# Selective scan of a four-layer model: decays moved to PSUM, B and C rows fetched spread from memory, part of a product moved to GpSimd

## The diff under test

The decays `dA` go to two double banks of PSUM, written there by ScalarE; VectorE clears their first columns. The rows of B and C are kept in float32 (`bcf`), stored to memory once, and from there SyncE's queue loads one row at a time, spread over all 128 partitions: each B row into one of four `bsb` buffers (ScalarE's copy and TensorE's selecting matmul for B are gone), and the C rows of the six states in `POOLC` into two `csb` buffers. GpSimd multiplies those six states by C, three states behind its own `dBu`; VectorE keeps the other ten. The C rows for VectorE have one PSUM bank in place of two. The output projection is issued in one piece, and `add_mamba` comes at the fifth state of the next chunk. Semaphores of the two expert layers are merged, with the counts shifted.

```diff
+POOLC = (0, 2, 5, 7, 10, 12)
-        dA = [sb(f"dA{k}", [P, 2, 2, L])[:, :, :, :] for k in (0, 1)] + [
-            lent[:, k * 2 * CH:(k + 1) * 2 * CH].rearrange("p (h b l) -> p h b l", h=2, b=2) for k in (0, 1)]
+        dA = [pairs[k][:, :, :].rearrange("p h (b l) -> p h b l", b=2) for k in (0, 1)]
+        csb = [lent[:, k * CH:(k + 1) * CH] for k in (0, 1)]
...
+            for c in range(NC):
+                sp.wait_ge(s("bcf"), c + 1)
+                sp.dma_start(bc_d[:, ts(c, CH)], bcf[:, ts(c, CH)]).then_inc(s("bc_out"), 16)
+            sp.wait_ge(s("bc_out"), 16 * NC)
+            sp.wait_ge(s("gates"), 1)
+            with sp.Fori(0, NC) as c:
+                for n in range(NS):
+                    sp.wait_ge(s("dBu"), c * NS + (n - 3 + CREDIT))
+                    sp.dma_start(bsb[n % 4], bc_d[n:n + 1, ts(c, CH)].to_broadcast([P, CH])).then_inc(s(f"b_in{n % 4}"), 16)
+                    if n in POOLC:
+                        i = both(n)[1]
+                        sp.wait_ge(s("hcp"), c * PC + (i - 1 + CREDIT))
+                        sp.dma_start(csb[i % 2], bc_d[NS + n:NS + n + 1, ts(c, CH)].to_broadcast([P, CH])).then_inc(s(f"c_in{i % 2}"), 16)
...
+            def pool_c(c, n):
+                pool.wait_ge(s(f"c_in{both(n)[1] % 2}"), c * (16 * PC // 2) + 16 * (both(n)[1] // 2 + 1))
+                pool.wait_ge(s("scan"), c * NS + (n + 1 + CREDIT))
+                pool.wait_ge(s("hsum"), c * 2 * NS + (2 * n - 6 + CREDIT))
+                nc.gpsimd.tensor_tensor(hc[n % 4], hs[n % 4], csb[both(n)[1] % 2].unsqueeze(1).to_broadcast([P, 2, CH]),
+                                        ALU.mult).then_inc(s("hcp"), 1)
             with pool.Fori(0, NC) as c:
                 for n in range(NS):
-                    pool.wait_ge(s("bsb"), c * NS + (n + 1 + CREDIT))
+                    pool.wait_ge(s(f"b_in{n % 4}"), c * (16 * NS // 4) + 16 * (n // 4 + 1))
                     pool.wait_ge(s("scan"), c * NS + (n - 3 + CREDIT))
                     nc.gpsimd.tensor_tensor(dBu[n % 4], u[:, :, ts(c, CH)], bsb[n % 4].unsqueeze(1).to_broadcast([P, 2, CH]),
                                             ALU.mult).then_inc(s("dBu"), 1)
+                    if n - 3 in POOLC:
+                        pool_c(c, n - 3)
...
+                act.wait_ge(s("scan"), c * NS + (n - 1 + CREDIT))
+                for h in range(2):
+                    nc.scalar.activation(
+                        dA[n % 2][:, h, :, 1:L], dlt[:, h, ts(c, CH)].rearrange("p (b l) -> p b l", b=2)[:, :, 1:L],
+                        ACT.Exp, scale=aneg[:, h * NS + n:h * NS + n + 1]).then_inc(s("dA"), 1)
...
-                times_c(c, d, n)
+                if n not in POOLC:
+                    times_c(c, d, n)
...
-            def b_row(c, d, n):
-                pe.wait_ge(s("bsb"), c * NS + (NS * d + n - 1 + CREDIT))
-                mm(pb[n % 2][:, :], pick[:, n, :], bc[:, chunk(c, d)], start=True, stop=True).then_inc(s("bbp"), 1)
```

More of the change, by code:

```diff
@@ L23 @@
 GT = 4
-LEAD = 4
+POOLC = (0, 2, 5, 7, 10, 12)
+OUT_AT = 3
 HEAD = 8
@@ L38, with both @@
 O_W2, O_B2, O_B1, O_GB = F, 2 * F, 2 * F + 1, 2 * F + 1 + FC
+def both(q):
+    whole, n = divmod(q, NS)
+    pool = whole * len(POOLC) + sum(k < n for k in POOLC)
+    return q - pool, pool
 class Steps:
@@ L80, in s @@
             return sems[name]
+        pairs = [ctx.enter_context(nc.psum_tensor(f"pb{k}", [P, 2, CH], fp32)) for k in range(4)]
+        pb = [pairs[k // 2][:, k % 2, :] for k in range(8)]
         x = sb("x", [P, T])
@@ L153, in build @@
         rden = sb("rden", [P, 4 * QUADS, 2])
-        pairs = [ctx.enter_context(nc.psum_tensor(f"pb{k}", [P, 2, CH], fp32)) for k in range(2)]
-        pb = [pairs[k // 2][:, k % 2, :] for k in range(4)] + [
-            ctx.enter_context(nc.psum_tensor(f"pb{k}", [P, CH], fp32)) for k in range(4, 8)]
         xs_d = [dram(f"xs{k}", (MT * ET, D)) for k in (0, 1)]
         ys_d = [dram(f"ys{k}", (MT * ET, D)) for k in (0, 1)]
+        bc_d = dram("bc_rows", (2 * NS, T))
         qk_d = dram("qk_parts", (2, KR // HD, HD, H, T), bf16)
@@ L174, in build @@
         bcr = [scr[DTR:DTR + 2 * NS, k, :] for k in (0, 1)]
+        bcf = hT[64:96, :, :].rearrange("p b l -> p (b l)")
         bmid = [scr[DTR:DTR + 2 * NS, 2 + k, 0:CH // 2].bitcast(bf16) for k in (0, 1)]
@@ L233, in build @@
         ALL_W = 16 * len(W_LOADS)
-        CONSTS, LATE_CONSTS = 7, 9
+        CONSTS, LATE_CONSTS = 7, 5
         CREDITED = {
[L239 to L242, removed]
+            "Activation": "ys_out0 ys_out1 ys_out2 ys_out3 ys_out4 ln2_hT  ln0_hT f0_h2T f1_h2T t_h1",
+            "DVE": "scan hc yg x_a t_ys t_ytT",
+            "PE": "hsum outp t_yp",
+            "Pool": "dBu hcp",
         }
@@ L252, in apart, with wait_hc @@
             eng.sem_inc(s("apart"), 1)
+        DC, PC = both(NS)
+        def wait_hc(eng, c, q):
+            if q % NS in POOLC:
+                eng.wait_ge(s("hcp"), c * PC + (both(q)[1] + 1 + CREDIT))
+            else:
+                eng.wait_ge(s("hc"), c * DC + (both(q)[0] + 1 + CREDIT))
         block = ctx.enter_context(nc.Block())
@@ L296, in experts @@
                         t = i * NB + m
-                        sp.wait_ge(s(f"f{k}_ytT"), t - NB + 1 + CREDIT)
+                        sp.wait_ge(s("t_ytT"), t + (k * MT - NB + 1 + CREDIT))
                         load_weights(t, m)
@@ L396, in _ @@
             nc.gpsimd.memset(big[:, 6 * T:6 * T + MT * P], 0.0).then_inc(s("zeroed"), 1)
-            for k in range(4):
-                nc.gpsimd.memset(dA[k][:, :, :, 0:1], 0.0).then_inc(s("late_consts"), 1)
             nc.gpsimd.memset(pick[:, :, :], 0.0).then_inc(s("pool_step"), 1)
@@ L449, in _ @@
             pool.wait_ge(s("u"), NC)
+            def pool_c(c, n):
+                pool.wait_ge(s(f"c_in{both(n)[1] % 2}"), c * (16 * PC // 2) + 16 * (both(n)[1] // 2 + 1))
+                pool.wait_ge(s("scan"), c * NS + (n + 1 + CREDIT))
+                pool.wait_ge(s("hsum"), c * 2 * NS + (2 * n - 6 + CREDIT))
+                apart(pool)
+                nc.gpsimd.tensor_tensor(hc[n % 4], hs[n % 4], csb[both(n)[1] % 2].unsqueeze(1).to_broadcast([P, 2, CH]),
+                                        ALU.mult).then_inc(s("hcp"), 1)
             with pool.Fori(0, NC) as c:
                 for n in range(NS):
-                    pool.wait_ge(s("bsb"), c * NS + (n + 1 + CREDIT))
+                    pool.wait_ge(s(f"b_in{n % 4}"), c * (16 * NS // 4) + 16 * (n // 4 + 1))
                     pool.wait_ge(s("scan"), c * NS + (n - 3 + CREDIT))
@@ L620, in _ @@
                 nc.scalar.activation(drs[c % 2], pb[6 + c % 2][0:DTR, :], ACT.Copy).then_inc(s("drs"), 1)
-                nc.scalar.activation(bc[64:96, ts(c, CH)], pb[6 + c % 2][64:96, :], ACT.Copy).then_inc(s("bc0"), 1)
+                nc.scalar.activation(bc[64:96, ts(c, CH)], pb[6 + c % 2][64:96, :], ACT.Copy)
+                nc.scalar.activation(bcf[:, ts(c, CH)], pb[6 + c % 2][64:96, :], ACT.Copy).then_inc(s("bcf"), 1)
                 mod_rows(0, (2 * c, 2 * c + 1))
@@ L650, in _, with decay @@
             act.wait_ge(s("dlt"), 2 * NC)
+            act.wait_ge(s("dA_edge"), 1)
+            def decay(c, n):
+                act.wait_ge(s("scan"), c * NS + (n - 1 + CREDIT))
+                for h in range(2):
+                    apart(act)
+                    nc.scalar.activation(
+                        dA[n % 2][:, h, :, 1:L], dlt[:, h, ts(c, CH)].rearrange("p (b l) -> p b l", b=2)[:, :, 1:L],
+                        ACT.Exp, scale=aneg[:, h * NS + n:h * NS + n + 1]).then_inc(s("dA"), 1)
             with act.Fori(0, NC) as c:
                 for n in range(NS):
[L653 to L661, removed]
+                    decay(c, n)
             def router(k):
@@ L674, in tile @@
                     if not first:
-                        act.wait_ge(s(f"f{k}_yp"), t - NB + 1 + CREDIT)
+                        act.wait_ge(s("t_yp"), t + (k * MT - NB + 1 + CREDIT))
                     act.wait_ge(s(f"tile_in{m}"), i * 32 + (32 + 32 * k * (MT // NB)))
                     for f in range(FC):
-                        act.wait_ge(s(f"f{k}_hid"), t * 2 + f // 2 + 1)
+                        act.wait_ge(s("t_hid"), t * 2 + (k * MT * 2 + f // 2 + 1))
                         nc.scalar.activation(h1[m][:, f, :], pb[1 + f // 2][:, (f % 2) * ET:(f % 2 + 1) * ET], func,
-                                             bias=blob[m][:, O_B1 + f:O_B1 + f + 1]).then_inc(s(f"f{k}_h1"), 1)
+                                             bias=blob[m][:, O_B1 + f:O_B1 + f + 1]).then_inc(s("t_h1"), 1)
                 def store(t, m):
-                    act.wait_ge(s(f"f{k}_ys"), t + 1 + CREDIT)
+                    act.wait_ge(s("t_ys"), t + (k * MT + 1 + CREDIT))
                     act.dma_start(ys_d[k][ds(t * ET, ET), :].rearrange("(q p) d -> p q d", p=P),
@@ L840, in bc_parts @@
                 t = ts(c, CH)
```

(80 more changed lines are left out.)

## What the kernel has to compute

```python
delta_p = delta @ adj
deltaA = jnp.exp(jnp.einsum('bld,dn->bldn', delta_p, A))          # A = -exp(A_log)
dBu = jnp.einsum('bld,bln,bld->bldn', delta_p, Bmat, xi)
def step(h, inputs):
    dA_t, dBu_t, C_t = inputs
    h = dA_t * h + dBu_t
    y_t = jnp.einsum('bdn,bn->bd', h, C_t)
    return (h, y_t)
_, ys = jax.lax.scan(step, h0, ...)                                # then + xi * D, * silu(res), @ out_proj_w
```

## Baseline

| what | value |
|---|---|
| median of the timed runs | 851.38 us |
| profiled execution / its span | 854.07 us / 852.3 us |
| busy over the span: TensorE, VectorE, ScalarE, GpSimd | 544.2, 596.0, 340.3, 443.6 us |
| first scan starts, last scan starts (timeline) | 101.05, 383.60 us |
| 166 to 235 us, busy of 69.00: TensorE, VectorE, ScalarE, GpSimd | 44.47, 68.86, 28.94, 62.67 us |
| the same stretch: granted TensorE clock | 0.90 |
| largest waits from 105 to 370 us: ScalarE for the spread B row | 136.6 us in 57 waits |
| GpSimd for ScalarE's copy of the B row | 20.8 us in 5 waits |

### One profiled run, no edit

How to read it: one execution, slowest core, us unless ns; L and a number is a source line. 1 busy time by engine, 2 the same in 40 slices (tenths; PEclk the granted TensorE clock), 3 DMA queues, 4 the chain that set the end, 5 groups by cost and what they waited for, 6 DMA issues and landing times.

```text
span 852.3 us, 8730 instructions
## 1 busy us (share of the span) xinstructions
PE 544.2 (64%) x2508; PEld 296.3 (35%) x2508; DVE 596.0 (70%) x799; ACT 340.3 (40%) x614; POOL 443.6 (52%) x254
## 2 busy tenths in 40 slices
PE   1797357666667667566636993553898885049950
PEld 1333022223223223223415882321444435028840
DVE  7898499999999999996961332865788827402322
ACT  0788443434344344320322441321677763114420
POOL 9008899999797797972479203750000005420015
PEclk9998677999898789887566997665999995559985
DMA  8200000000000000000131751398235000415713
GB/s 242 88 1 0 0 0 2 0 0 0 0 0 0 0 0 0 1 0 0 40 127 52 203 161 53 109 175 195 40 48 69 2 2 0 152 52 155 212 46 90
DMA packets 58003, 49.39 MB, mean 58 GB/s; under 512 B 6064, under 2 KB 52592, under 8 KB 57968
## 3 DMA queue, kind: packets, MB, share of 16 engines
q1 hardware_dynamic: 47760, 40.83, 19.3%
q0 software_dynamic: 2048, 4.20, 1.6%
q10 hardware_dynamic: 8160, 3.93, 1.6%
HBM read 31.51 MB, written 17.30 MB: 57 GB/s over the span
## 4 chain that ended last, share of the span: by engine, by line
DVE 37%; PE 28%; issue 14%; POOL 9%; DMA 4%; ACT 4%; SPq 2%; DVEq 1%; POOLq 0%; ACTq 0%
DVE scr L885 10%; DVE hT L885 9%; PE pb L1387 7%; PE pb L1395 6%; POOL xs L486 3%; PE pb L1492 3%; DVE xn L808 3%; PE pb L1478 3%; DVE big L834 2%; POOL big L496 2%; PE pb L1311 2%; DVE big L814 2%; DVE stats L796 1%; ACT scr L759 1%; PE pb L1378 1%
## 5 line engine op out<-in xcount | busy, mean ns | idle before, releaser
L455 POOL TENSOR_TENSOR modrow<-big,scr 128x1024 f32<-128x1024 f32 x32 | 129.9, 4075 | 20.8 <-ACT scr L655 20.8
L455 POOL TENSOR_TENSOR scr<-big,scr 128x1024 f32<-128x1024 f32 x32 | 121.8, 3821 | 9.3 <-DVE scr L885 7.0
L885 DVE TENSOR_TENSOR_SCAN scr<-dA,scr 128x1024 f32<-128x1024 f32 x32 | 108.1, 3381 | 4.2 <-POOL scr L455 4.2
L885 DVE TENSOR_TENSOR_SCAN hT<-modrow 128x1024 f32<-128x1024 f32 x32 | 104.2, 3256 | 0.0
L496 POOL DMA_INDIRECT big<-ys,posi x32 | 31.0, 970 | 131.1 <-DMA ys<-big 122.0
L679 ACT ACTIVATE scr<-pb,big 128x256 f32<-128x256 f32 x120 | 50.2, 471 | 119.0 <-PE pb L1387 118.5
L655 ACT ACTIVATE scr<-pb 128x512 f32<-128x512 f32 x64 | 38.2, 596 | 145.0 <-PE pb L1298 145.0
L1141 DVE TENSOR_REDUCE mx<-pb 128x4 f32<-128x1024 f32 x64 | 77.0, 1216 | 24.3 <-PE pb L1461 23.2
L1302 PE MATMUL pb<-bc,pick 128*128 (+1 forms) x64 | 27.7, 432 | 96.4 <-DVE scr L893 62.1
L759 ACT ACTIVATE scr<-pb 128x512 f32<-128x512 f32 x128 | 71.2, 591 | 36.7 <-PE pb L1478 35.3
L1311 PE MATMUL pb<-scr,ident 128*128 128x512 f32 x128 | 73.3, 699 | 0.0
(11 more groups left out here) (205 smaller groups left out, 1077.6 us busy)
## 6 DMA issues: line engine op xcount, KB each, us to landing
big<-in_blob SPq DMA_DIRECT2D x30, 515.5 KB, 3.8
big<-qk_parts SPq DMA_DIRECT2D x32, 192.0 KB, 5.4
xs<-big SPq DMA_DIRECT2D x4, 960.0 KB, 8.8
big<-xs SPq DMA_DIRECT2D x30, 128.0 KB, 3.6
ys<-big ACTq DMA_DIRECT2D x30, 128.0 KB, 3.6
qk_parts<-scr SPq DMA_DIRECT2D x8, 384.0 KB, 7.6
qk_parts<-scr SPq DMA_DIRECT2D x8, 256.0 KB, 7.7
x<-in_x SPq DMA_DIRECT2D x4, 256.0 KB, 5.6
```

The lines of the kernel that those rows point to most:

```text
L455: nc.gpsimd.tensor_tensor(dBu[n % 4], u[:, :, ts(c, CH)], bsb[n % 4].unsqueeze(1).to_broadcast([P, 2, CH]), ALU.mult).then_inc(s("dBu"), 1)
L885: V.tensor_tensor_scan(hs[n % 4].rearrange("p h t -> p (h t)"), dA[n % 4][:, :, :, :].rearrange("p h b l -> p (h b l)"), dBu[n % 4].rearra ...
```

## Measured

The kernel now needs 7.9% less time.

| | before | after |
|---|---|---|
| median of the timed runs, same chip | 852.11 us (849.89 to 854.21) | 784.18 us (782.09 to 788.13) |
| ratio, 95% interval | | 0.9209 [0.9165, 0.9253] |
| span of the profiled execution | 852.3 us | 782.0 us |
| first scan starts | 101.05 us | 104.33 us |
| first statistics of the next layer (end of the scan stage) | 397.69 us | 328.99 us |

The changed kernel is 7.9% faster. Of the 70.3 us between the two profiled spans 68.7 us are there at the end of the scan stage (397.69 - 328.99); the stage itself is 72.0 us shorter and begins 3.3 us later. All that follows it together is 1.6 us shorter.

A forecast was written before the change was run, and what follows sets the result against it. The prediction took VectorE to bound the scan stage. Four chunks at 55 us instead of 70 give 60 to 65 us, less some 3 us at the start: 790 us predicted, range 773 to 812 us, from 852.11 us measured before.

The forecast's parts named there:

- the two engines slow each other: Scan stage before: beside each other a scan takes 3.26 us instead of 2.45, a GpSimd product 4.32 instead of 2.33.
- a decay operand in PSUM ends it: Scan stage: scans with decays from PSUM take about 2.37 us start to start, GpSimd products about 2.33 us.
- VectorE bounds the stage before: Scan stage: scan and multiplication by C fill 4.3 us per state on VectorE, about 70 us per chunk.
- The strongest way to end slower: Scan stage: PSUM decays don't free GpSimd; 22 products at 4.3 us, chunk 95 us, kernel about 950 us; slower 0.05.
- The sum per chunk: Scan stage: VectorE 52 us, GpSimd 51 us, nearly level; with waits for each other or rows, 55 us.
- The feed: B row loads: issued three to four products ahead, about two (4.7 us) behind a waiting C row; short stalls within 55 us.
- The start: Ahead of the scan: extra copies of B and C and the first loads cost some 3 us.
- TensorE stayed under the period: Scan stage: TensorE loses the B rows and stays under 55 us while its clock is mostly high.

## Looking back

### Why the prediction held, and what was off in it

The forecast was 790 us (773 to 812); measured were 784.18. The main cause of the gain is that the scan reads its decays from PSUM: with the decays alone put back into SBUF the kernel took 902.3 us, and with the scan alone reading constant tiles in SBUF, ScalarE still writing to PSUM, 900.0 us.

**That the two engines slow each other, and that a decay operand in PSUM ends it, was right.** The trace before had it in three durations: GpSimd's product 2.33 us alone and 4.32 beside scans, a scan 2.45 us past GpSimd's last product and 3.26 beside one, and a multiplication with one operand in PSUM at 1.19 us in either case. After, the scans take 2.28 us and the products 2.35, one over the other. The Trainium skill's page "SBUF — State Buffer", section "Who interferes with whom", says that a VectorE instruction with two SBUF inputs contends with a GpSimd instruction that reads SBUF, that one with at most one SBUF input (outside two-port modes) does not, that the pair of ports the two share is an exclusive lock, and that the order of issue decides who blocks. These traces agree: beside GpSimd in the steady state a scan from two SBUF operands took 3.26 to 4.4 us, one from PSUM and SBUF 2.28.

**That VectorE bounds the stage before, with a scan and a multiplication of 4.3 us, was the step that was off.** The 4.3 us were read as VectorE's own work. That work is 3.3 us per state, start to start 2.21 for the scan (214.07 to 216.28 us after) and 1.11 for the multiplication (212.96 to 214.07): with decays in PSUM and all products by C on VectorE a chunk of 16 states took 59.5 to 60.4 us, of which VectorE was busy 55.8, for 72.27 before, and the kernel 803.3. What set the period was a scan and a GpSimd product taking turns: with the decays in SBUF each ended about 2.15 us after the other's end, 4.30 us for the two. A kernel with decays in SBUF, all products by C on VectorE and B rows from memory had the same work on VectorE and took a period of 4.68 us in most of the stage, 871.2 us in all. VectorE showed 68.86 of 69.00 us busy before because a scan's recorded time includes its wait for the other engine: 3.26 us, for 2.28 when it began with GpSimd idle.

**The six products moved to GpSimd are worth 19 us, and only with the decays in PSUM.** With them on VectorE and the decays in PSUM the kernel took 803.3 us; with the six on GpSimd it took 784.2. With the decays in SBUF the same move went from 871.2 to 902.3 us (the latter in one run), since there a moved product is one more turn for scans to wait for. The strongest way to end slower that was named (each of 22 products at 4.3 us, a chunk of 95 us, 950 us in all) has the right sign for that case and is too long: a chunk took 83.0 us, since it has only 16 scans: 16 of the 22 products wait for one and take about 4.3 us, and six keep about 2.3.

**The sum per chunk was close, and two errors partly cancelled.** Forecast were 52 us of work for VectorE, 51 for GpSimd and 55 for the chunk, for 70 before. Measured between two additions into `x` are 52.6 to 52.9, for 72.27 before. In these two chunks GpSimd was busy 50.9 us each and VectorE 50.1. GpSimd's 22 products came at about 2.32 us start to start (51.0), with 1.9 us of waits for rows in the chunk from 177 to 230 us (1.16 and 0.77). VectorE's 52 took a scan as 2.37 us start to start, from one at the stage's end beside which GpSimd was at work on other tiles; it was 2.21. So a chunk gave 19.5 us where 15 were forecast, 78 us in four. Of these the stage kept 72, where 60 to 65 were forecast: it took 7.6 us beyond four such chunks before and 13.5 after (296.6 and 224.7 us in all), and the forecast had no term for that growth. The kernel gave 68 us where 61 were forecast.

**The feed was sized rightly.** B rows were expected to come late now and then behind a C row that waits for its buffer: GpSimd waited 13.2 us for rows in ten waits, 4.27 of it at the start, on loads with a median landing of 4.8 us. SyncE's queue stood 122.8 us in 22 waits for a buffer of the C rows between 99 and 325 us, and the B rows behind such a wait went out late and together: four from 192.17 us, and the first product that needed one of them waited 0.77 us. The start was put at some 3 us later; the first scan begins 3.3 us later. TensorE stayed under the period, 41 to 42 us busy of 55.

### What to carry to other kernels

Where VectorE and GpSimd work side by side, look for VectorE instructions with two SBUF tensors and time both engines' instructions where the other is idle: if each is longer beside the other, move one operand of VectorE's instruction to PSUM before shifting work between the two. Shifting work to GpSimd while the conflict is there cost 31 us here (871.2 to 902.3), and gained 19 us once it was gone (803.3 to 784.2). A VectorE that is busy without a gap may be waiting inside its instructions; compare the duration with that of the same instruction alone, and take that from a moment when the other engine is idle (2.28 us for the scan here, 2.45 where GpSimd had only changed to other work).

### What the runs showed of the hardware

A scan from two SBUF operands and a GpSimd product on SBUF operands did not share: with decays in SBUF, scan and product each ended 2.14 to 2.15 us after the other's end, whatever their own starts (165.08 to 173.74 us of that run), so the time beside each other is the sum of the two. Which of them waits depends on which started first: where the product began at a scan's end it kept its 2.36 us and the next scan grew to 3.65 (decays in SBUF, all products by C on VectorE); where it was issued inside a scan, as mostly in the kernel before, it grew to 4.3 and the scan to 3.26. Reading the decays from PSUM cost the scan nothing: 2.28 us for 128 x 1024 in float32, as for the first scan from SBUF in the run with the decays there, which took 2.29 us. Loading one row of 512 floats from memory onto all 128 partitions (256 KB) took a median of 4.8 us with a second such load often in front of it in the queue.
